# Mixing-phase transfers reordered, and three row norms done tile by tile inside the feed-forward units

### Which function is being tuned?

```python
x = x + attn(layernorm(x))                      # autocorrelation mixing: rfft, top 6 lags, softmax, weighted shifts
x = x + xattn(layernorm(x), ctx, mask, bias, Wq, Wk, Wv, Wo)   # 32 heads, softmax(q k^T / sqrt(128) + bias)
x = x + ffn(layernorm(x))                       # (silu(h Wg) * (h Wu)) Wd, weights dequantised from 4 bits
```

### What does the change do?

Mixing phase: the first two `ctx` slices are loaded behind the first transposes and no longer ahead of them; `inv` and the rest of `x` (3 MB) are loaded once the first slice has been turned and no longer as soon as the first rows are in; the transposes into `xT` come last in each half turn. Attention: only chunk 0 is normalised here, and in the last full turn `add_rows` of tiles 0 and 1 moves ahead of `prob_lo` and `proj_lo(2)`. Feed-forward: chunks 1, 2 and 3 are normalised inside the units (starts at units 0, 10 and 20), with two tiles' statistics a unit, the aggregate and the first part of the root in one unit, the normalisation on ScalarE, and the halves and transposes by tile.

```diff
@@ -246,8 +246,6 @@
             sp.dma_start(x1[:, 0:QT, :], xv[:, 0:QT, :]).then_inc(s_x0, 16)
             sp.dma_start(fwd[:, :, :, :], d["fwd"]).then_inc(s_fwd, 16)
             sp.dma_start(x1[:, QT:2 * QT, :], xv[:, QT:2 * QT, :]).then_inc(s_x1, 16)
-            for u, st in enumerate(streams):
-                sp.dma_start(st.raw[:, :, :], cv[:, :, tokens(u, 0)]).then_inc(st.landed, 16)
 
             def turn(dst, xs, a, t, landed):
                 sp.dma_start_transpose(dst, xs[:, a, t, :]).then_inc(landed, 16)
@@ -259,14 +257,6 @@
                     if cb < NQ - 1:
                         sp.wait_ge(sw.c_lo, cb + 1)
                         sp.dma_start(sw.raw[:, :, :], cv[:, :, tokens(w, cb + 1)]).then_inc(sw.landed, 16)
-                if late:
-                    v, cl = late
-                    sl = streams[v]
-                    for a in range(2):
-                        sp.wait_ge((sl.ln2_hi, sl.ln2_lo)[a], cl + 1)
-                        for t in range(QT):
-                            at = (first_tile(v, cl) + t) * P
-                            turn(g.xT[:, a, :, at:at + P], sl.xs1, a, t, sl.xT_in[a])
                 if first:
                     x, cn = first
                     sn = streams[x]
@@ -284,6 +274,17 @@
                         for a in range(2):
                             sp.wait_ge((st.w_hi, st.w_lo)[a], QT * cf + t + 1)
                             turn(st.rowsT[:, a, :, t * P:(t + 1) * P], st.xs2, a, t, st.weights_in[a])
+                if late:
+                    v, cl = late
+                    sl = streams[v]
+                    for a in range(2):
+                        sp.wait_ge((sl.ln2_hi, sl.ln2_lo)[a], cl + 1)
+                        for t in range(QT):
+                            at = (first_tile(v, cl) + t) * P
+                            turn(g.xT[:, a, :, at:at + P], sl.xs1, a, t, sl.xT_in[a])
+                if is_turn(n, 0):
+                    for u, st in enumerate(streams):
+                        sp.dma_start(st.raw[:, :, :], cv[:, :, tokens(u, 0)]).then_inc(st.landed, 16)
 
             half_turns(sp, half)
 
@@ -293,6 +294,9 @@
             sp.wait_ge(streams[1].inverse, QT * NQ)
             load_weight(sp, g, 2, 0)
             load_weight(sp, g, 3, 0)
+            for u, st in enumerate(streams):
+                for a in range(2):
+                    sp.wait_ge(st.xT_in[a], 16 * QT * (NQ - u))
 
         @block.gpsimd
         def _(pool):
@@ -317,6 +321,8 @@
                     v, cl = late
                     sl = streams[v]
                     pool.wait_ge(sl.ln2_hi, cl + 1)
+                    if cl == NQ - 1:
+                        pool.wait_ge(sl.xT_in[1], 16 * QT * cl)
                     pool.tensor_tensor(sl.xs1[:, 1, :, :], sl.xn[:, :, :], sl.xs1[:, 0, :, :],
                                        ALU.subtract).then_inc(sl.ln2_lo, 1)
                 if first and not is_turn(n, 0):
@@ -398,7 +404,17 @@
                                          bias=offset[:, o + t:o + t + 1], scale=rstd[:, o + t:o + t + 1])
                 ins.then_inc(done, 1)
 
+            def load_rest():
+
+                for a in range(2):
+                    act.wait_ge(streams[0].rows_in[a], 16 * QT)
+                act.dma_start(inv[:, :, :, :], d["inv"]).then_inc(s_inv, 16)
+                xv = d["x"].rearrange("b s d -> (b s) d").rearrange("(t p) d -> p t d", p=P)
+                act.dma_start(x1[:, 2 * QT:, :], xv[:, 2 * QT:, :]).then_inc(s_x, 16)
+
             def half(n, front, back, late, first):
+                if is_turn(n, 1):
+                    load_rest()
                 if back:
                     w, cb = back
                     sw = streams[w]
@@ -417,6 +433,8 @@
                     sl = streams[v]
                     normalise(n, late, 0, sl.ln2)
                     act.wait_ge(sl.ln2, cl + 1)
+                    if cl == NQ - 1:
+                        act.wait_ge(sl.xT_in[0], 16 * QT * cl)
                     act.activation(sl.xs1[:, 0, :, :], sl.xn[:, :, :], ACT.Copy).then_inc(sl.ln2_hi, 1)
                 if front:
                     act.wait_ge(st.powered, cf + 1)
@@ -468,10 +486,6 @@
                     act.wait_ge(st.scaled, cf + 1)
                     act.activation(g.cT[:, 0, :, tokens(u, cf)], st.raw[:, :, :], ACT.Copy).then_inc(st.c_hi, 1)
 
-            act.wait_ge(s_x0, 16)
-            act.dma_start(inv[:, :, :, :], d["inv"]).then_inc(s_inv, 16)
-            xv = d["x"].rearrange("b s d -> (b s) d").rearrange("(t p) d -> p t d", p=P)
-            act.dma_start(x1[:, 2 * QT:, :], xv[:, 2 * QT:, :]).then_inc(s_x, 16)
             half_turns(act, half)
 
         @block.vector
@@ -679,7 +693,7 @@
         oT_ps = ctx.enter_context(nc.psum_tensor("oT_ps", [P, 2, HP, TT, S], F32))
         out_ps = ctx.enter_context(nc.psum_tensor("out_ps", [P, 2, 512], F32))
 
-        norms = [RowNorm(g, c + 1, c * TT, TT, norm_small, norm_xn, norm_xs[c]) for c in range(NCH - 2)]
+        norms = [RowNorm(g, c + 1, c * TT, TT, norm_small, norm_xn, norm_xs[c]) for c in range(1)]
 
         QT = TT // 2
         tail = RowNorm(g, 0, NCH * TT - QT, QT, norm_small,
@@ -711,7 +725,7 @@
 
         def norm_of(i, c):
 
-            return norms[c - 1] if i == NP - 1 and 0 < c < NCH - 1 else None
+            return norms[0] if i == NP - 1 and c == 1 else None
 
         def unpacked_at(i, c):
 
@@ -760,8 +774,8 @@
                     sp.wait_ge(s_biased, NCH * i + c + 2)
                     load_bias(i if c < NCH - 2 else i + 1, (c + 2) % NCH)
                 turn_probs(i, c)
-                if i == NP - 1 and c > 1:
-                    norms[c - 2].turn(sp)
+                if i == NP - 1 and c == 2:
+                    norms[0].turn(sp)
                 if c == 0 and not (isinstance(i, int) and i == NP - 1):
                     for w in range(4):
                         sp.wait_ge(s_wlo[w], i + 1)
@@ -786,7 +800,6 @@
                         load_gate_up(sp, g, at[0] + 1)
 
             pairs(sp, step_and_unpack, lambda: tail.turn(sp))
-            norms[1].wait_turned(sp)
 
         @block.gpsimd
         def _(pool):
@@ -1098,11 +1111,10 @@
                 if more and last_turn(i, c):
                     softmax_top(*after(i, c))
                     softmax_end(*after(i, c))
+                    add_rows(i, c, (0,))
                     prob_lo(*after(i, c))
+                    add_rows(i, c, (1,))
                     proj_lo(2, *after(i, c))
-                    add_rows(i, c, (0, 1))
-                    dve.wait_ge(g.n_lo, norm.index)
-                    norm.normalise(dve)
                     add_rows(i, c, (2, 3))
                     return
                 if more:
@@ -1314,12 +1326,15 @@
 
         group_ps = ctx.enter_context(nc.psum_tensor("group_ps", [P, BANKS, CH], F32))
         down_ps = ctx.enter_context(nc.psum_tensor("down_ps", [P, TT, D], F32))
-        norms = [RowNorm(g, c + 1, c * TT, TT, norm_small, norm_xn, norm_xs) for c in (NCH - 2, NCH - 1)]
-        STARTS = (0, NT + 6)
+        norms = [RowNorm(g, c + 1, c * TT, TT, norm_small, norm_xn, norm_xs) for c in range(1, NCH)]
+        norm_offset = sb("norm3_offset", [P, TT])
+        STARTS = (0, NT - 1, 2 * NT - 2)
 
         s_group, s_act_out, s_dve_out = sem("f_group"), sem("f_act_out"), sem("f_dve_out")
         s_gate, s_sig, s_silu, s_inn, s_inn_hi, s_inn_lo = (
             sem(f"f_{x}") for x in ("gate", "sig", "silu", "inn", "inn_hi", "inn_lo"))
+        s_norm_scaled, s_norm_xn, s_norm_hi, s_norm_lo = (
+            sem(f"f_norm_{x}") for x in ("scaled", "xn", "hi", "lo"))
         s_down, s_half, s_sum = (sem(f"f_{x}") for x in ("down", "half", "sum"))
         s_store, s_wd = g.s_store, g.s_wd
 
@@ -1351,11 +1366,21 @@
             sp.wait_ge(g.s_d_kept, 16 * NT)
             for j in range(NT):
                 sp.dma_start(wd[:, j, :, :], g.wd_kept[j]).then_inc(s_wd, 16)
-            norms[0].turn(sp)
+
+            def turn_norm(k):
+                norm = norms[k]
+                for t in range(TT):
+                    at = (norm.tile + t) * P
+                    for a in range(2):
+                        sp.wait_ge((s_norm_hi, s_norm_lo)[a], TT * k + t + 1)
+                        sp.dma_start_transpose(xT[:, a, :, at:at + P], norm_xs[:, a, t, :]
+                                               ).then_inc(g.n_turned[norm.index], 16)
+
+            turn_norm(0)
             outv = d["out"].rearrange("b s d -> (b s) d").rearrange("(t p) d -> p t d", p=P)
             for t in range(NCH * TT):
-                if t == TT:
-                    norms[1].turn(sp)
+                if t in (TT, 2 * TT):
+                    turn_norm(t // TT)
                 sp.wait_ge(s_sum, t + 1)
                 sp.dma_start(outv[:, t:t + 1, :], x1[:, t:t + 1, :]).then_inc(s_store, 16)
             sp.wait_ge(s_store, 16 * NCH * TT)
@@ -1431,6 +1456,19 @@
                     act.wait_ge(s_down, down_done(n - RING, TT - 1))
```

(63 more changed lines are left out.)

### What does the profiler show before the change?

How to read it: one execution, slowest core, us unless ns; L and a number is a source line. 1 busy time by engine, 2 the same in 40 slices (tenths; PEclk the granted TensorE clock), 3 DMA queues, 4 the chain that set the end, 5 groups by cost and what they waited for, 6 DMA issues and landing times. The chain is left out here.

```text
span 2003.7 us, 37756 instructions
## 1 busy us (share of the span) xinstructions
PE 1904.2 (95%) x16112; PEld 1063.6 (53%) x16112; DVE 1341.8 (67%) x2439; ACT 707.6 (35%) x1155; POOL 361.2 (18%) x254
## 2 busy tenths in 40 slices
PE   3888799999999999999999999999999998899998
PEld 2655455565555555556555565555655554334343
DVE  4888556666666676666666666765666657788876
ACT  3666223333232323233232323232332322454454
POOL 1343200000000001000010000010000001466665
PEclk8999899999999999999999999999999999999999
DMA  6444421222212121322212121312212112110100
GB/s 178 87 95 78 102 67 40 75 64 53 73 43 73 39 78 39 91 67 49 73 44 78 39 73 41 76 34 63 64 22 69 27 22 48 64 27 17 43 11 33
DMA packets 260105, 118.27 MB, mean 59 GB/s; under 512 B 214368, under 2 KB 245856, under 8 KB 259680
## 3 DMA queue, kind: packets, MB, share of 16 engines
q1 hardware_dynamic: 258240, 111.65, 22.5%
q10 hardware_dynamic: 1696, 4.19, 0.6%
HBM read 75.16 MB, written 7.08 MB: 41 GB/s over the span
## 5 line engine op out<-in xcount | busy, mean ns | idle before, releaser
L94 PE MATMUL out_ps<-wo_split,headsT 128*128 128x512 f16 x1536 | 353.6, 382 | 5.4 <-DVE x L1052 3.3
L94 PE MATMUL proj_ps<-cT,wk_split 128*128 128x512 f16 x1536 | 345.2, 382 | 5.8 <-DVE qT L1004 5.8
L94 PE MATMUL proj_ps<-xT,wq_split 128*128 128x512 f16 x1536 | 343.3, 380 | 3.7 <-DVE wq_split L996 3.7
L94 PE MATMUL proj_ps<-wv_split,cT 128*128 128x256 f16 x3072 | 346.5, 273 | 0.0
L94 PEld LDWEIGHTS proj_ps<-wv_split,cT 128*128 128x128 f16 x3072 | 295.5, 98 | 36.7
L810 POOL TENSOR_TENSOR bias<-bias,mask 128x512 f32<-128x512 f32 x64 | 85.8, 1342 | 1045.3 <-DMA bias<-in_fside_Bx32xSxS 1045.3
L94 PEld LDWEIGHTS proj_ps<-cT,wk_split 128*128 128x128 f16 x1536 | 150.8, 98 | 190.2 <-issue 6.9
L94 PEld LDWEIGHTS proj_ps<-xT,wq_split 128*128 128x128 f16 x1536 | 150.4, 98 | 186.1 <-DVE wq_split L996 4.2
L94 PEld LDWEIGHTS out_ps<-wo_split,headsT 128*128 128x128 f16 x1536 | 140.5, 98 | 189.4 <-DVE x L1052 44.8
L1004 DVE SCALAR_TENSOR_TENSOR kT<-proj_ps,kT 128x512 f16<-128x512 f32 x128 | 88.5, 691 | 197.4 <-ACT kT L930 197.4
L1376 PE MATMUL group_ps<-xT,gu_int 128*128 128x512 f16 x704 | 185.2, 383 | 15.2 <-DVE part L1473 12.2
(11 more groups left out here) (126 smaller groups left out, 1998.1 us busy)
## 6 DMA issues: line engine op xcount, KB each, us to landing
bias<-in_fside_Bx32xSxS SPq DMA_DIRECT2D x64, 256.0 KB, 2.9
room<-in_L_xattn_Wq SPq DMA_DIRECT2D x16, 512.0 KB, 4.0
room<-in_L_xattn_Wk SPq DMA_DIRECT2D x16, 512.0 KB, 5.0
room<-in_L_xattn_Wv SPq DMA_DIRECT2D x16, 512.0 KB, 6.0
room<-in_L_xattn_Wo SPq DMA_DIRECT2D x16, 512.0 KB, 6.7
gu_raw<-in_gu_q SPq DMA_DIRECT2D x11, 512.0 KB, 4.5
out<-x SPq DMA_DIRECT2D x16, 256.0 KB, 2.0
x<-in_x ACTq DMA_DIRECT2D x1, 3072.0 KB, 18.5
```

Of the source, the lines that this page charges most:

```text
L94: mm = eng.matmul(out, lhs(a, k), rhs(b, k), start=(first and n == 0 and m == 0), stop=(last and n == end and m == len(PASSES) - 1))
```

### What were the times without the change?

| | |
|---|---|
| median of three runs | 1999.65 us |
| the profiled execution: own time, span | 2005.52 us, 2003.7 us |
| PE (TensorE matmul) busy | 1904.2 us (95%) |
| DVE (VectorE) busy | 1341.8 us (67%) |
| ACT (ScalarE) busy | 707.6 us (35%) |
| POOL (GpSimd) busy | 361.2 us (18%) |
| mean granted TensorE clock | 0.988 |

### Faster or slower?

Change in run time: -0.84%.

The changed kernel took 1986.73 us (median of six runs, 1980.37 to 1988.82) against 2002.51 us for the kernel before, run beside it (six runs, 1996.74 to 2005.18). The ratio is 0.9916, with a 95% interval of 0.9904 to 0.9928: 0.84% or 16.8 us faster (0.84% of 2002.51); the two medians themselves lie 15.8 us apart. The profiled execution took 1984.92 us with a span of 1983.0 us, so the two profiled spans differ by 20.7 us, more than the medians do: the profiled execution of the kernel before was slower than its median (2005.52 against 2002.51 us), and that of the changed kernel faster.

A forecast was written before the change was run, and what follows sets the result against it. TensorE, busy 95% of the span, was taken as the bound, so only its idle or low-clock time could return. Terms 7.5 + 6 + 2 = 15.5 us, rounded up to 18, gave 1982 us, range 1971 to 1993.

The forecast's parts named there:

- Start: First slice of the mixing phase: TensorE's first matmul moves from 24.50 to about 17.0 us, 7.5 us saved.
- perhaps 9: Upper bound, in us, for the time saved by the earlier first matmul at the start of the mixing phase.
- Later half turns: Rest of the mixing phase: no change, as TensorE did not wait for the transposes into `xT`.
- End of the attention: Without the second norm and with the first additions ahead, wait and clock losses go: together about 6 us.
- The third term: Last chunk at the end of the attention: about as much clock loss regained again as the 1.6 us before it.
- Feed-forward part: Work by tiles takes 6 us from two norms; the norm from the attention gives 4 back; net 2 us.
- the rounding: Sum of 15.5 us raised to 18 for the upper bound of the earlier start, giving 1982 us.
- The strongest way to the other side: Second slice's transposes wait behind moved bulk, giving 7.5 us back; third norm costs 10 us on VectorE; about 2004 us.

### Why the direction and the size were right, and which terms were not

The forecast was 1982 us within 1971 to 1993; the kernel took 1986.73 us, 16.8 us less than before by the ratio of 0.9916. It had been counted from 1999.65 us, the median of three executions; six gave 2002.51 for the same kernel, which is 2.9 of the 4.7 us between forecast and time. Main cause: TensorE, busy 95% of the span, gets idle time back in four places, and two of them give most of it. At the start the first transposes no longer share the DMA engines with the bulk loads (6.6 us), and at the end of the attention one norm's work on VectorE no longer delays the additions that TensorE waits for (6.2 us in the changed kernel's trace, 7.9 in that of a kernel with only the attention and feed-forward parts changed). With these two parts alone the kernel ran in 0.9945 of the time; with the earlier start alone, in 0.9964; with the order of the transposes alone, in 0.9985.

Start. The prediction took 7.5 us, from the 4.3 us that lay between the second slice's low half and its transform. Measured were 6.4 us at the first matmul and 6.6 at the second slice; with the start alone it was 6.4 and 6.2. Mechanism right, size 1 us off: the first transform begins 5.45 us after the low half is ready (12.66 to 18.11), not 4.3. The low half was the wrong event to count from. Four transposes hold SyncE's queue for 5.22 us from 11.43 us on, and TensorE starts 6.7 us after the first of them; at the second slice of the changed kernel they hold it for 5.13 us from 30.46 on, and TensorE starts 6.5 us after the first (37.00). The prediction added "perhaps 9"; that bound has nothing behind it in the runs. The Trainium skill, DMA: Bandwidth & Descriptors, "Issuing engines are not separate DMA queues", says that transfers started by different engines run on the same 16 DMA engines and interleave. The trace of before agrees: transposes issued by SyncE from 11.42 us on landed by 24.50 while the bulk issued by ScalarE and SyncE was under way (DMA busy for a share of 0.93 until then), and with only the bulk moved behind them, by 18.10.

Later half turns. The prediction said that they would not change, since the transposes into `xT` were not what TensorE waited for. This step failed. TensorE waited 5.4 us in four half turns for the transposes behind them in the same queue. With the order alone changed, that stretch became 3.1 us shorter (147.81 to 144.75); more than half of the wait returned as a longer wait for the weights' transposes (6.4 to 9.5 us). The prediction asked whether TensorE waited for the moved transfers themselves, and not whether it waited for the ones queued behind them.

End of the attention. The prediction had 6 us: 3.3 of wait, 1.6 and about as much again of clock. The stretch became 6.2 us shorter in the changed kernel's trace, and 7.9 where the last chunk's matmuls also ran at the full clock. With the additions put back into their old place it took 39.39 us, against 46.60 before and 38.70 with both, so the removed norm made 7.2 us of the gain and the moved additions 0.7. The wait of 3.3 us and the 1.6 us of clock behind it went as forecast. The third term did not come in the changed kernel's own trace: the last chunk's 24 matmuls took 7.03 us there, as before, and 5.34 in the other four kernels without that norm. In its place stands 1.0 us that the prediction did not name, so that its 6 us are met in part by luck: the kernel before ends the attention only when the second norm's eight transposes have landed (`norms[1].wait_turned(sp)`, a line that the change drops):

```profile
1694.68 10.38 SPq L1201 DMA_TRANSPOSE xT<-room  x8
```

They hold SyncE's queue until 1705.06 us, past TensorE's last output matmul at 1704.66, and TensorE waited 2.09 us ahead of the feed-forward part; in all five kernels without that norm it waited 1.05. That the transposes are what it waited for is read from these rows and the dropped line, and was not tried alone.

Feed-forward part. The prediction had 6 us from two norms by tile, 4 us given back to the third, net 2. Measured: 2.7 us net, in a part that took 294.3 to 296.5 us in three traces of the same code, so the net is 0.4 to 2.7. Against a kernel that leaves the norms in the units out (278.38 us), a norm of before cost 9.3 us and a norm by tile 5.3 (6.1 from the slowest trace): two became 8.0 us cheaper and the third took 5.3 back. By these figures both terms were too small by a quarter, and that the net was nearly met is luck: the errors cancelled. With the halves back in one piece and the normalisation back on VectorE a norm cost 7.1 us, 1.8 more, so these two together explain 1.8 of the 4.0 us. The other 2.2 were not tried alone. Most of them lie, by the rows, in the clock. Windows of 2 us around a norm's root in the kernel before:

```profile
1736.00:1738.00 2.00, 0.60 (x3) 0.10 (x1) 1.89 (x4) 1.32 (x3) 1.26 (x1) 1.00 0.00 0
1738.00:1740.00 2.00, 1.37 (x4) 0.40 (x5) 1.89 (x4) 0.00 (x0) 0.00 (x0) 0.79 0.00 0
1740.00:1742.00 2.00, 2.00 (x6) 0.76 (x5) 0.43 (x1) 1.21 (x2) 0.41 (x1) 0.50 0.00 0
1742.00:1744.00 2.00, 2.00 (x9) 0.83 (x8) 1.56 (x3) 0.00 (x0) 1.47 (x2) 0.85 0.01 4
```

TensorE stands idle for 1.76 us behind VectorE's aggregate and chain, and the granted clock then falls to 0.50 (1.2 GHz). The lost clock is at most 2 x (0.21 + 0.50 + 0.15) = 1.7 us, an estimate from the last three windows, and it happens once for each of the two norms. With two tiles' statistics a unit and starts at units 0, 10 and 20 the clock stays at 1.00 through all of the norms, in the changed kernel and also with the halves in one piece. In their place the clock is lost at the very end: in all four kernels with three norms in the units the last 12 matmuls of the program took 4.0 to 4.5 us, and 2.76 in the other four, which is some 1.5 us of the three norms' 15.9. The Trainium skill, TensorE: Matmul & The Clock Gate, Part 1, says that the clock has two levels, set by how busy the array has recently been; the rows agree, 1.00 before the idle time and 0.50 after it. The step from "no drop" to "cheaper by 2.2 us" is argued from rows, not shown by a run.

Sum. The terms gave 15.5 us; the forecast rounded them up to 18 on the strength of the 9 us for the start. The measured 16.8 us lie between the two, and that closeness is in part luck: the start gave 1 us less than its term, the half turns 3 us where the prediction had nothing, and the rounding had no run behind it. The strongest way to the other side did not come: the second slice's wait stayed at 3.7 us with the bulk moved ahead of it, and the third norm cost 5.3 to 6.1 us and not 10.

### What carries over to other kernels?

One transpose held SyncE's queue for about 1.27 us here, so ask of every transfer in a queue who waits for those behind it: one that nobody waits for soon belongs at the back, even if it is short. When TensorE is the bottleneck and a norm runs in the slack of the other engines, price it by a kernel that leaves it out: three norms cost 15.9 us here, of which only 6.5 were idle time of TensorE, and no wait for VectorE in that stretch was longer than 1.2 us. A difference of two profiled spans (20.7 us) can hold scatter of a stage that was not touched; cut both traces at common events before it is explained.

### What did the runs show that was not expected?

The length of a wait alone does not tell here whether the clock falls. With the halves in one piece TensorE waited 15.1 us in 28 pieces, up to 1.9 us, and the granted clock stayed at 1.00 through all the norms; in the kernel before, with 12.2 us in 20 pieces of up to 1.8 us, it fell in both norms. Two of these waits:

```profile
1884.94 1.26 PE L1396 MATMUL group_ps<-xT,gu_int 128*128 128x512 f16 x4 [1.85 <-DVE part L1506]
```

```profile
1738.37 0.60 PE L1376 MATMUL group_ps<-xT,gu_int 128*128 128x512 f16 x2 [1.76 <-DVE part L1473]
```

The first is from the kernel with the halves in one piece, and the clock stayed at 1.00 in the 4 us behind it; the second is from the kernel before, and the clock was 0.79 and 0.50 in the two windows of 2 us behind it. The last wait of the program, 2.5 to 2.8 us in all eight kernels, was followed by the low clock in four of them and by the full clock in the other four. What makes the difference was not tried.

The passage from the mixing phase to the attention is where executions of one program part: its groups of 24 matmuls take 5.34 or 7.03 us, and the stage around it scatters by 5.8 us over eight kernels.
